# Decoder layer on eight cores: the second pair of experts in single passes of split parts, and parts of the attention and graph stages in another order

**Profiler page.** The page is one execution under the profiler, slowest core; times in us unless marked ns, Lnnn a source line. Parts: engine busy times, 40 slices in busy tenths (PEclk is TensorE's granted clock), DMA queues, the critical chain, the costliest instruction groups (busy, mean ns, idle before and its releaser), DMA issues.

```text
span 113.7 us, 2082 instructions; the slowest of 8 cores (112.4 to 113.7 us)
## 1 busy us (share of the span) xinstructions
PE 105.4 (93%) x775; PEld 76.1 (67%) x775; DVE 75.6 (66%) x205; ACT 64.6 (57%) x156; POOL 15.5 (14%) x29
## 2 busy tenths in 40 slices
PE   7999999889999999798999999999999999999950
PEld 2343686667776668465665476566999999999820
DVE  2203999665943798999568776389997597752221
ACT  3311464546775999996639952189765367016210
POOL 7000297033331202000000000120000000000000
PEclk9999999999999999999999999999999999999998
DMA  2999559999999999980000000000000000000001
GB/s 58 246 218 275 183 109 287 270 275 286 337 330 324 426 320 282 301 303 0 6 0 0 0 0 0 0 0 3 0 6 0 0 0 0 6 0 0 0 0 46
DMA packets 4095, 13.92 MB, mean 122 GB/s; under 512 B 821, under 2 KB 2229, under 8 KB 3958
## 3 DMA queue, kind: packets, MB, share of 16 engines
q1 hardware_dynamic: 3798, 13.27, 39.4%
q10 hardware_dynamic: 288, 0.52, 1.3%
HBM read 13.66 MB, written 0.13 MB: 121 GB/s over the span
## 4 chain that ended last, share of the span: by engine, by line
PE 60%; DVE 22%; ACT 13%; issue 2%; POOL 0%; DVEq 0%; ACTq 0%
PE PS L966 13%; PE PS L982 11%; PE PS L558 7%; ACT work L401 6%; PE PS L975 3%; ACT work L392 3%; PE PS L567 2%; PE PS L717 2%; DVE work L1020 2%; PE PS L672 2%; DVE negm L1052 2%; PE PS L707 2%; PE PS L627 2%; PE PS L680 1%; DVE work L1131 1%
## 5 line engine op out<-in xcount | busy, mean ns | idle before, releaser
L966 PE MATMUL PS<-w,spare 128*128 128x352 f32 x96 | 18.4, 338 | 0.2 <-DVE w L1088 0.2
L966 PEld LDWEIGHTS PS<-w,spare 128*128 128x128 f32 x96 | 15.7, 189 | 0.9 <-issue 0.4
L558 PE MATMUL PS<-const-bfloat16-1.0 128*128 128x512 bf16 x47 | 15.4, 454 | 0.8 <-PEq L1426 0.8
L982 PE MATMUL PS<-probs,work 128*128 128x256 f32 (+1 forms) x56 | 13.3, 381 | 0.0
L401 ACT ACTIVATE work<-work,gmin 128x256 f32<-128x256 f32 x24 | 12.0, 514 | 0.2
L982 PEld LDWEIGHTS PS<-probs,work 128*128 128x128 f32 (+1 forms) x56 | 10.2, 190 | 1.4 <-issue 0.3
L392 ACT ACTIVATE work<-PS,self 128x256 f32<-128x256 f32 x24 | 9.2, 495 | 3.2 <-PE PS L634 3.2
L1318 DVE SCALAR_TENSOR_TENSOR qk<-gy,comb,PS 128x176 f32<-128x176 f32 x20 | 7.0, 393 | 5.9 <-PE PS L966 5.9
L1131 DVE CUSTOM_DVE_ANT_0 work<-work,mk 128x256 f32<-128x256 f32 x24 | 9.0, 420 | 1.4 <-ACT work L392 1.4
L558 PEld LDWEIGHTS PS<-const-bfloat16-1.0 128*128 128x128 bf16 x47 | 5.1, 113 | 6.7 <-issue 4.7
L717 PE MATMUL PS<-con,work 128*128 128x128 f32 x48 | 7.8, 285 | 1.5 <-ACT work L401 1.3
(11 more groups left out here) (198 smaller groups left out, 191.8 us busy)
## 6 DMA issues: line engine op xcount, KB each, us to landing
probs<-in_wdown SPq DMA_DIRECT2D x1, 3584.0 KB, 14.9
wg_sb<-in_wgate SPq DMA_DIRECT2D x2, 1760.0 KB, 15.7
wu_sb<-in_wup SPq DMA_DIRECT2D x2, 1760.0 KB, 20.6
wqkv_sb<-in_wqkv ACTq DMA_DIRECT2D x2, 256.0 KB, 3.9
gw<-in_gatw SPq DMA_DIRECT2D x1, 371.0 KB, 6.8
xT_sb<-in_xT SPq DMA_DIRECT2D x2, 128.0 KB, 3.7
wqkv_sb<-in_wqkv SPq DMA_DIRECT2D x1, 256.0 KB, 6.4
x<-in_bvo SPq DMA_DIRECT2D x1, 256.0 KB, 6.7
```

Of the source, the lines that this page charges most:

```text
L558: pe.matmul(PS[:, bank, 0:cols], warm[:, 0:P], warm[:, 0:cols], start=True, stop=True, skip_group_check=True)
L966: mm = pe.matmul(PS[:, bank + c % 2, 0:CH], a, b, start=(n == 0), stop=(n == len(terms) - 1))
L982: mm = pe.matmul(PS[:, 4, 0:D], hidT[0:n, i, :], wd_sb[0:n, i, :], start=False, stop=(i == NHT - 1), skip_group_check=True)
```

**Starting point.**

| What | Before |
|---|---|
| Device time, median of 3 (lowest to highest) | 115.36 us (115.14 to 115.6) |
| Device time of the profiled execution | 115.45 us |
| Its span on the slowest core (all cores) | 113.7 us (112.4 to 113.7) |
| Busy PE / DVE / ACT / POOL | 105.4 / 75.6 / 64.6 / 15.5 us |
| Granted TensorE clock, by core | 0.991 to 1.0 |
| Chain that ended last, shares | PE 60%, DVE 22%, ACT 13%, issue 2% |
| L966, gate and up of the experts on PE | x96, 18.4 us |
| L558, `keep_warm` on PE | x47, 15.4 us |
| L1088, `low_weights` on DVE, mean of one | 883 ns (up), 881 ns (gate) |
| L470, `high_weights` on ACT, mean of one | 786 ns (gate), 779 ns (up) |

**Computes.**

```python
x = _layernorm(x + attn(x, w_qkv, b_qkv, w_out, b_out))
x = _layernorm(x + xattn(ctx_512, x, W0, a_self0, a_neigh0, b0, W1, a_self1, a_neigh1, b1))
x = _layernorm(x + ffn(x, gate_w, expert_gate_w, expert_up_w, expert_down_w, shared_...))

# graph layer, 8 heads of 32
e = leaky_relu(attn_self[:, :, None] + attn_neigh[:, None, :], 0.2) + MASK_VAL * (1.0 - adj)[None]
out = elu(einsum('hnm,hmo->hno', softmax(e), feat) + b)
# experts, E = 16 of 176, shared 704
rw, sel = top_k(softmax(x @ gate_w.T), 4)
acc = acc + (silu(x @ gw.T) * (x @ uw.T)) @ dw.T * w[:, None]
```

**Modification.** Chunk 1 is now computed from split parts too (`WHOLE` 2 to 1). Its two high parts are made where those of chunk 2 were; its low part of the up weights moves from the experts' stage into the stage of the own rows. The parts of chunk 2 are made after the graph layer: high parts ahead of ScalarE's copy of the turned row, low parts on VectorE on both sides of the normalised row. In the attention stage part 6 is turned ahead of part 5, part 7 later, and GpSimd's addition of the bias to the residual goes behind its second mask. In the second graph layer the bias and the first node scores go ahead of turn 7, the features ahead of the self scores, and a `keep_warm` of two is dropped.

```diff
--- before.py
+++ after.py
@@ -31,7 +31,7 @@
 NCH = FH // CH
 NHT = -(-FH // P)
 NGRP = -(-NHT // 4)
-WHOLE = 2
+WHOLE = 1
 SLOTS = 3
 
 WARM_START, WARM_LOAD, WARM_FOLD, WARM_ROPE, WARM_NORM, WARM_UNIT, WARM_SUMS = 14, 2, 3, 1, 2, 1, 1
@@ -232,7 +232,7 @@
 
 
         turn_bank = (4, 6, 5, 7, 4, 5, 6, 7)
-        turns = (0, 1, 2, 3, 4, 5, 6, 7)
+        turns = (0, 1, 2, 3, 4, 6, 5, 7)
         maxima_bank = (0, 2, 0, 2, 0, 2)
         numerators_bank = (4, 4, 4, 0, 2, 4)
         weighed_at = ((7, 7, 7, 7), (6, 6, 6, 3))
@@ -313,18 +313,17 @@
                                ALU.mult).then_inc(S["sel_ready"], 1)
 
 
-            pool.wait_ge(S["bias_loaded"], 16)
-            pool.wait_ge(S["xres_loaded"], 16)
-            for t in range(NT):
-                ins = pool.tensor_tensor(xres[:, t, :], xres[:, t, :], brow[:, 1, :], ALU.add)
-            ins.then_inc(S["xres_ready"], 1)
-
-
             for i in range(6):
                 pool.wait_ge(S["exp_done"], i + 1)
                 blocks = p0[:, 8 * i:8 * i + 8, :] if i < 2 else p1[:, 4 * (i - 2):4 * (i - 1), P:T]
                 pool.affine_select(blocks, blocks, [[0, 8 if i < 2 else 4], [1, P]], ALU.is_ge, 0.0, base=0,
                                    channel_multiplier=-1).then_inc(S["masked"], 1)
+                if i == 1:
+                    pool.wait_ge(S["bias_loaded"], 16)
+                    pool.wait_ge(S["xres_loaded"], 16)
+                    for t in range(NT):
+                        ins = pool.tensor_tensor(xres[:, t, :], xres[:, t, :], brow[:, 1, :], ALU.add)
+                    ins.then_inc(S["xres_ready"], 1)
 
             pool.wait_ge(S["half_ready"], 1)
 
@@ -447,10 +446,11 @@
             high_part(1, q3, 0, 2, "q3_hi")
             turned_parts(2)
             high_part(1, k3, D, 1, "k3_hi")
-            for n in range(3, 8):
+            for n in (3, 4, 6, 5):
                 turned_parts(n)
             turned_maxima(0)
             numerators(0)
+            turned_parts(7)
             numerators(1)
             act.wait_ge(S["bias_rows_loaded"], 32)
             act.wait_ge(S["proj_ps"], NT)
@@ -513,6 +513,8 @@
             own_elu_exp(0)
             spread_reciprocals(1)
             own_elu_exp(1)
+            for w in range(2):
+                high_weights(WHOLE + 1, w)
 
             act.wait_ge(S["x2T_ps"], 1)
             act.activation(x2T[:, 0, :], PS[:, 5, 0:P], ACT.Copy).then_inc(S["x2T_ready0"], 1)
@@ -744,20 +746,21 @@
             pe.wait_ge(S["qT_dve"], 2)
             pe.wait_ge(S["qT_act"], 2)
             scores(1)
-            turn_parts(5)
             pe.wait_ge(S["klo_dve"], 1)
             turn_parts(6)
-            turn_parts(7)
+            turn_parts(5)
             pe.wait_ge(S["smax_done"], 1)
+            mask_scores(2)
+            pe.wait_ge(S["qT_act"], 4)
+            scores(2)
             pe.wait_ge(S["qT_act"], 5)
-            mask_scores(2)
-            scores(2)
             turn_maxima(0)
             pe.wait_ge(S["sel_ready"], 1)
             scoresT(0)
             pe.wait_ge(S["smax_done"], 2)
             mask_scores(3)
             scores(3)
+            turn_parts(7)
             pe.wait_ge(S["exp_done"], 1)
             scoresT(1)
             pe.wait_ge(S["smax_done"], 3)
@@ -896,14 +899,13 @@
             keep_warm(WARM_UNIT, 3)
             turn_weights(6)
             weigh_features(5, 0, 5)
+            bias_of_second(0)
+            second_nodes(0)
             turn_weights(7)
-            second_nodes(0)
             spread_sums(1)
             weigh_features(7, 0, 5)
+            second_features(0)
             second_self(0)
-            bias_of_second(0)
-            second_features(0)
-            keep_warm(WARM_TURN, 3)
             second_nodes(1)
             second_self(1)
             keep_warm(WARM_SPLIT, 5)
@@ -1246,9 +1248,10 @@
                     dve.wait_ge(S["feat_ps"], 3)
                     dve.tensor_copy(feat[:, 1, 1, :, :], PS[:, 2, D:2 * D].rearrange("p (h o) -> p h o", o=GO)
                                     ).then_inc(S["feat_ready"], 1)
+                    low_weights(WHOLE, 1)
             turned_weights(UNITS)
+            turned_weights(UNITS + 1)
             own_reciprocals(0)
-            turned_weights(UNITS + 1)
             turned_weights(UNITS + 2)
             own_reciprocals(1)
             dve.wait_ge(S["aT_ps"], UNITS + OWN_UNITS)
@@ -1267,11 +1270,13 @@
             steps.wait(n)
             steps.link(dve.bn_aggr(meanvar[:, 2, :], halfstats[:, :, :].rearrange("p k s -> p (k s)")))
             dve.tensor_scalar(vareps[:, 2:3], meanvar[:, 2, 1:2], EPS, None, ALU.add).then_inc(S["var_ready"], 1)
+            low_weights(WHOLE + 1, 0)
             normed(2, PS[:, back_bank[0]:back_bank[1] + 1, 0:P], x2.rearrange("p (k q) -> p k q", k=KD)).then_inc(S["x2_ready"], 1)
             dve.wait_ge(S["x2T_ps"], 2)
             dve.tensor_copy(x2T[:, 1, :], PS[:, 6, 0:P]).then_inc(S["x2T_ready1"], 1)
 
 
+            low_weights(WHOLE + 1, 1)
             dve.wait_ge(S["logit_ps"], 1)
             dve.tensor_reduce(negtop[:], PS[:, 7, 0:NE], AX.X, ALU.max, negate=True).then_inc(S["top_ready"], 1)
             dve.wait_ge(S["gate_exp"], 1)
@@ -1321,9 +1326,7 @@
                 for g in range(0, NGRP, 2):
                     if group_chunk(g) == c - 1:
                         turned_hidden(g)
-                if c == 0:
-                    low_weights(WHOLE, 1)
-                elif c + 2 < NCH:
+                if c and c + 2 < NCH:
                     for w in range(2):
                         low_weights(c + 2, w)
             for g in range(0, NGRP, 2):
```

**After the run.** New time over old: 0.9885, so faster.

The kernel after takes 113.94 us, the median of 6 executions, against 115.16 us of the kernel before beside it (115.1 to 115.6). The ratio is 0.9885, 95% interval 0.9866 to 0.9904: 1.1% faster, about 1.3 us. One execution of the kernel after, at 124.56 us, was disturbed and is not in the ratio.

The account below looks back on a forecast made before the run. It took the kernel as a chain of waits from engine to engine, TensorE ending most links, clock full. 0.7 + 0.6 + 0.2 = 1.5 us off 115.36 gave 113.9 us, 113.1 to 114.9 in 8 cases of 10.

Parts of the forecast that it names:

- its three places: Where the chain waits and a saving counts: attention scores 0.7 us, the graph's second layer 0.6, the experts 0.2.
- a give-back of 0.2 us in the graph stage: Graph's second layer: the low part moved into the own rows' stage and the later reciprocals return about 0.2 us.
- a cost of 0.3 us on each of two subtractions: Low parts between variance and normalised row and ahead of the router's maximum: 0.3 us each at least, more if GpSimd is held up.
- a net gain in the experts: Experts: some 0.4 us from single passes and 0.3 from the wait gone, against two low parts; counted as 0.2 net.
- predicted 0.7: Attention scores: GpSimd's addition moved and part 6 turned ahead of part 5, 0.4 to 0.9 us saved, 0.7 likely.
- the copy of part 7 fits into ScalarE's idle time: Attention stage: the later copy of part 7 was expected to fit into ScalarE's idle time; no separate size given.
- predicted 0.8 less 0.2: Graph's second layer: about 0.8 us from filling TensorE's idle time and clearing work ahead of second node scores, about 0.2 returned.
- the 0.54 us wait: Graph's second layer: TensorE idled 0.54 us before turn 7; node scores 0 were to fill most of that.
- predicted 0.4 + 0.3 less 0.6: Experts: twelve single passes save some 0.4 us, the low-part wait gone another 0.3; two low parts cost 0.3 each at least.

**Why the time fell by 1.3 us, and where the prediction was off.**

The prediction, 113.9 us, met the measured 113.94 us, and its direction and its three places held. That it met to 0.04 us is partly luck: it took 1.5 us off 115.36 us, while the kernel fell by 1.3 us from the 115.16 us measured beside it. Three of its terms were mis-sized: a give-back of 0.2 us in the graph stage that did not come, a cost of 0.3 us on each of two subtractions that fell as 0.57 us on one, and a net gain in the experts added up as 0.2 where its terms give 0.1.

**The main cause.** Two reorderings made the gain, in the attention and in the graph stage, and not the splitting of the second pair of experts. All of this is read on the chain from the first rotary product to the statistics of the last norm. With the attention stage's part alone the kernel took 0.994 of the time before, and the chain lost 0.68 us. With the graph stage's part alone it took 0.9933, and the chain lost 0.75 us. With both, and the second pair of experts back in full passes, it took 113.82 us, not to be told from the 113.94 us of the whole change; the chain was 0.12 us longer. 0.68, 0.75 and 0.12 add to the 1.55 us that the chain lost. Two single moves are most of it: one GpSimd addition that no longer runs beside VectorE's low part of the keys (0.50 us) and two matmuls on constants left out (0.44 us).

**The attention stage: predicted 0.7, measured 0.68 alone.** The reading was that VectorE's low part of the keys, 0.88 us, runs beside a GpSimd addition and would halve. It took 0.41 us, and with the addition put back alone it took 0.88 again and the chain grew by 0.50. So about three quarters of this term is one instruction of another engine, moved to where nobody waits. What is left for the new order of turns and copies is 0.18; no run has it by itself. That the copy of part 7 fits into ScalarE's idle time was right of ScalarE, but TensorE's late turn of that part held up the next scores: they start 0.20 us behind the end of the first exponentials, 0.06 before. So of the 0.81 us that the first exponentials gained, 0.66 were left at the first graph mask.

**The graph stage: predicted 0.8 less 0.2, measured 0.75.** The term that was wrong is the 0.2 us given back by the later reciprocals and the low part moved into the own rows' stage. The low part gave nothing back: with the second pair in full passes, and so no low part in that stage, the variance of the own rows comes 58.77 us behind the first product, as in the kernel after. The later reciprocals were not tried alone; in the trace the last copy of the own weights starts 0.69 us behind its turn on TensorE before and 0.70 after. Of the 0.75, the two fillers ahead of the second node scores are 0.44, shown by leaving them out alone. The input of their successor had been ready 0.21 us before the first of them started, so they filled no idle time and held up work. Putting the first node scores into the 0.54 us wait was worth less than that wait: turn 7 now starts 0.34 us behind its input (51.87 against 51.53), and the elu that all hangs on came only 0.1 us earlier on the chain (45.42 us behind the first rotary product before, 44.66 after, and 0.66 of that were the attention's).

**The experts: predicted 0.4 + 0.3 less 0.6, which is 0.1 and was counted as 0.2; measured 0.12 net.** Between the first gate matmul and the first turned hidden tile the kernel gained 0.74 us (7.17 to 6.43), and both gains came at about their predicted size. In full passes the matmul records start 0.296 us apart, eight for the two matrices of a pair, 2.37 us; single passes of split parts start 0.162 us apart, twelve of them, 1.95 us. That is 0.42 us. The wait for the low part had made two steps 0.50 and 0.24 us long where 0.16 is usual, 0.41 us in all; in the kernel after it is gone, but one of the twenty-four passes starts 0.25 us behind the one ahead of it, 0.09 more than usual, for a reason that stays open. That is 0.32 us. The idle time in front of the waiting matmul, 0.18 us, understates such a wait, since the ends of matmuls are modelled; starts are the safer measure. The Trainium skill, in "FP8 and Floating Point Precision" under TensorE Precision Notes, has true float32 as four passes through the array; an estimate by that page is 16 passes against 12 for a pair, a quarter less. The trace shows less than that, 1.95 against 2.37, 18% less.

**The cost was placed on two spots and fell on one.** A float32 subtraction of 0.88 us behind the variance, and one ahead of the router's maximum, were each put at 0.3 us or more, and more if GpSimd were held up, which is what happened at the first. It cost 0.57: with that subtraction cut to 8 columns of 352 alone, GpSimd's power went back from 1.14 to 0.55 us and the chain lost 0.57. It delays the row not by its own length, which the power would have hidden for the most part, but by holding GpSimd: the subtraction ends at 70.11, the power 0.42 us later. The second moved the router's maximum from 0.65 to 0.78 us behind its matmul; TensorE has no wait between there and the first turned hidden tile, so by the trace it cost nothing, though no run leaves it out alone. The last 0.06 us of the sum are lost behind that tile, and what loses them was not looked into.

**The two meetings of VectorE and GpSimd look like the same thing.** In the attention stage VectorE waits for GpSimd (0.88 against 0.41 us), at the norm GpSimd waits for VectorE (1.14 against 0.55 us); in both the engine that started second ends a little after the first. On three cores of the kernel before, the subtraction started 0.60, 0.53 and 0.27 us before the end of GpSimd's additions; it took 0.88, 0.81 and 0.55 us, and ended 0.28 us behind them each time. The Trainium skill, in "SBUF — State Buffer" under Who interferes with whom, says that a VectorE instruction with two inputs from SBUF contends with a GpSimd instruction that reads SBUF, that the shared ports are an exclusive lock, and that the order of issue decides who blocks. These two meetings agree with that, in both directions, with the numbers above. A third does not: beside a GpSimd instruction of 2.95 us that reads a few constants and spreads them over a tile, a VectorE subtraction of the same form took 0.48 us and ended 1.47 us before GpSimd did. So which GpSimd instruction runs matters, and the trace has to be asked each time.

**What to carry to other kernels.**

Before moving work into another engine's idle time, look at what GpSimd does at that moment: here one addition in the wrong place cost 0.50 us and one VectorE subtraction beside a GpSimd instruction on a single column 0.57 us, and neither shows in busy shares. Fillers that keep TensorE busy are worth checking one at a time against the start of their successor's input: two of them cost 0.44 us. A wait on TensorE is better read from the starts of its matmuls than from the idle time in front of one: 0.18 us of idle time stood for a wait of 0.41. And a gain made in one stage should be compared with the stage ahead of it that now does the preparing: 0.74 us came in the experts and 0.57 went at the norm before them.

**What the runs showed of the hardware that was not expected.**

A GpSimd instruction on 128x1 elements, 0.55 us alone, took 1.12 to 1.14 us when VectorE's two-input subtraction had started 0.16 us ahead of it, and ended 0.40 to 0.42 us behind the subtraction's end, not right at it.

Not every GpSimd instruction holds VectorE up. Timeline of the kernel before, core 7:

```profile
14.95 2.95 POOL L312 TENSOR_SCALAR w<-con 128x1024 fp32r<-128x1024 f32 x1
...
15.95 0.48 DVE L1036 TENSOR_TENSOR qk<-work,qk 128x256 fp32r<-128x256 f32 x1
```

The same VectorE subtraction took 0.88 us at 18.68, beside the additions. Why the first of them ran nearly free was not looked into.

Leaving out fillers of 0.45 us at one spot did not move the granted clock: 0.991 to 1.0 over the cores before, 0.991 to 1.0 without them, 0.997 to 1.0 in the kernel after.

A core that starts up to 1.3 us earlier doesn't always end so much earlier. In the run without the two fillers core 0 began at 9.33 and needed 99.37 us, core 1 began at 9.67 and needed 99.45; cores 2 to 7 began at 10.24 to 10.47 and needed 98.68 to 98.71. The difference is made ahead of the first exponentials (13.38 and 13.48 us behind the first product against 12.72 to 12.74), where TensorE waited 1.15 and 1.25 us for a load on those two cores and at most 0.42 on the others. Timeline of core 0:

```profile
11.84 1.99 PE L581 MATMUL PS<-wqkv_sb,xT_sb 128*128 128x256 f32 x8 [1.15 <-DMA wqkv_sb<-in_wqkv]
```

Where the load is there in time, an early start is kept: core 1 of the kernel before began at 9.41 and needed 99.13 us.
